# Constant products on TensorE ahead of nine waits in a two-batch transformer kernel

### What is the reference?

```
x = x + cross_attention0(layernorm(x), ctx)      # 16 heads of 8, softmax, output projection
x = x + expert_ffn0(layernorm(x))                # 8 experts computed, the best 2 weighted
x = x + cross_attention1(ctx, layernorm(x))      # the layer's own residual and layernorm
x = x + encoder_block(x)                         # rope self-attention, shared + routed FFN, rmsnorms
```

### What does the change do?

A table names nine steps and a number for each, 49 in all. In these steps PE first waits for the step's PSUM buffer, then issues that number of products of `identb` with four copies of itself (128 rows, 512 columns, bf16) into the buffer, and then waits for the data. The products' results are overwritten by the step. In all KT, QT and MTR steps, also those that issue no products, the two waits change places; XT changes only where it is in the table.

```
+KEPT_BUSY = {("MTR", 0, 0): 5, ("MTR", 0, 3): 2, ("XT", "n2", 1): 4, ("QT", 1, 1, 0): 14, ("MTR", 1, 5): 5, ("KT", 0, 0): 9,
+             ("KT", 0, 1): 3, ("MTR", 2, 0): 2, ("MTR", 2, 1): 5}
...
+            def keep_busy(step, ps):
+
+                moving = identb[:, :].unsqueeze(1).broadcast_to([P, 4, P])
+                for _ in range(KEPT_BUSY.get(step, 0)):
+                    mm(ps, identb[:, :], moving)
+
             def XTstep(step, kind, b):
 
+                if step in KEPT_BUSY:
+                    wait_free(misc, step)
+                    keep_busy(step, small_ps(step))
...
             def KT(step, b, u):
+                wait_free(ring, step)
+                keep_busy(step, ring_ps[ring.buf(step)][:, 0, :])
                 pe.wait_ge(*after("SPLITK", b))
-                wait_free(ring, step)
...
             def QT(step, layer, b, u):
 
+                wait_free(ring, step)
+                keep_busy(step, ring_ps[ring.buf(step)][:, 0, :])
                 pe.wait_ge(*after("SPLITQ_POOL" if (layer, b) in POOL_SPLITS else "SPLITQ", layer, b))
-                wait_free(ring, step)
...
                 b, g = divmod(i, GR)
+                wait_free(misc, step)
+                keep_busy(step, small_ps(step))
                 pe.wait_ge(*after_max(layer, i))
-                wait_free(misc, step)
```

### What does the profiler show before the change?

The page is one execution under the profiler, slowest core; times in us unless marked ns, Lnnn a source line. Parts: engine busy times, 40 slices in busy tenths (PEclk is TensorE's granted clock), DMA queues, the critical chain, the costliest instruction groups (busy, mean ns, idle before and its releaser), DMA issues.

```text
span 366.6 us, 5813 instructions
## 1 busy us (share of the span) xinstructions
PE 308.5 (84%) x2146; PEld 162.5 (44%) x2146; DVE 278.8 (76%) x703; ACT 203.0 (55%) x242; POOL 92.0 (25%) x144
## 2 busy tenths in 40 slices
PE   1679899999998996584877859889889999999990
PEld 0553565577685753572721114242223233745530
DVE  2886667643588968879799699897999851887985
ACT  3245658656664785346452646875779998501200
POOL 4322131010110364319825143911111020011001
PEclk9995889999999999567585587998999999999996
DMA  7910000000000000000000000000000000000000
GB/s 221 431 70 0 2 3 1 2 0 3 0 2 0 2 3 0 0 2 0 2 0 1 3 0 0 2 2 0 2 0 1 2 2 1 0 2 0 30 0 30
DMA packets 1900, 7.48 MB, mean 20 GB/s; under 512 B 208, under 2 KB 336, under 8 KB 1488
## 3 DMA queue, kind: packets, MB, share of 16 engines
q1 hardware_dynamic: 1872, 7.11, 5.2%
HBM read 6.58 MB, written 0.52 MB: 19 GB/s over the span
## 4 chain that ended last, share of the span: by engine, by line
PE 57%; DVE 21%; issue 10%; ACT 7%; POOL 3%; DMA 1%; POOLq 0%; SPq 0%; ACTq 0%; DVEq 0%
PE ring_ps L578 30%; PE out_ps L578 13%; DVE mx L1112 10%; PE ring_ps L674 3%; ACT pT L896 3%; PE misc_ps L578 2%; PE misc_ps L709 2%; ACT qT L880 2%; PE misc_ps L759 1%; ACT hid L924 1%; PE ring_ps L709 1%; DVE Z L960 1%; DVE X L1288 1%; PE misc_ps L595 1%; PE ring_ps L664 1%
## 5 line engine op out<-in xcount | busy, mean ns | idle before, releaser
L896 ACT ACTIVATE pT<-ring_ps 128x1024 f32<-128x1024 f32 (+1 forms) x96 | 94.5, 1025 | 35.3 <-PE ring_ps L578 33.2
L1112 DVE TENSOR_REDUCE mx<-ring_ps 128x2 f32<-128x1024 f32 (+1 forms) x96 | 99.5, 1076 | 13.9 <-PE ring_ps L578 13.1
L506 POOL TENSOR_TENSOR rstd<-var,consts 128x4 f32<-128x4 f32 x14 | 14.7, 1051 | 122.1 <-DVE var L982 62.0
L578 PE MATMUL ring_ps<-XT,f 128*128 128x512 f32 x96 | 44.8, 602 | 0.6 <-ACT hid L924 0.3
L578 PE MATMUL out_ps<-pT,V 128*32 128x512 f32 x256 | 39.8, 666 | 0.0
L545 POOL TENSOR_SCALAR pT<-pT 77x1024 f32<-77x1024 f32 x8 | 23.0, 2880 | 36.4 <-ACT pT L896 36.4
L578 PE MATMUL ring_ps<-f,hid 128*128 128x512 f32 (+1 forms) x96 | 31.8, 487 | 0.0
L578 PEld LDWEIGHTS ring_ps<-f0y,hid 128*128 128x128 f32 x256 | 29.7, 192 | 3.8 <-issue 3.1
L578 PE MATMUL ring_ps<-f0y,hid 128*128 128x128 f32 x256 | 30.9, 277 | 0.1
L578 PE MATMUL ring_ps<-qT,kT 51*128 51x512 bf16 x128 | 24.7, 412 | 6.9 <-DVE mx L1112 3.6
L1288 DVE SCALAR_TENSOR_TENSOR X<-ring_ps,gw,X 128x128 f32<-128x128 f32 x64 | 18.0, 344 | 16.1 <-PE ring_ps L578 15.9
(11 more groups left out here) (185 smaller groups left out, 459.1 us busy)
## 6 DMA issues: line engine op xcount, KB each, us to landing
f<-in_f SPq DMA_DIRECT2D x1, 1669.0 KB, 15.2
f<-in_f SPq DMA_DIRECT2D x1, 1028.0 KB, 8.4
f0y<-in_f0y SPq DMA_DIRECT2D x1, 1024.0 KB, 10.4
X<-in_x SPq DMA_DIRECT2D x2, 256.0 KB, 4.5
wb<-in_wb SPq DMA_DIRECT2D x1, 512.0 KB, 11.2
rows<-in_rows SPq DMA_DIRECT2D x1, 512.0 KB, 11.4
trig<-in_trig SPq DMA_DIRECT2D x1, 512.0 KB, 12.0
out<-ACC SPq DMA_DIRECT2D x2, 256.0 KB, 2.0
```

The costliest lines, as they stand in the source:

```text
L506: return pool.tensor_tensor(out, a, c, op)
L578: return nc.tensor.matmul(out, lhsT, rhs, start=start, stop=stop)
L896: nc.scalar.activation(probs_buf(layer, i, kt)[0:parts_, 2 * half:2 * half + 2, :], ring_ps[ring.buf(step)][0:parts_, :, :], ACT.Exp, scal ...
L1112: V_.tensor_reduce(dst, src, AX.X, ALU.max).then_inc(ring.read_sem(step), 1)
```

### What were the times without the change?

| what | value |
|---|---|
| median of three runs | 364.91 us |
| the three runs | 364.82, 364.91, 368.45 us |
| the profiled execution, its own time | 368.39 us |
| its span, first to last instruction | 366.6 us |
| mean granted TensorE clock in it | 0.884 |
| busy: PE, DVE, ACT, POOL | 308.5, 278.8, 203.0, 92.0 us |

### What was predicted before the run?

PE at half clock was taken to be mostly on the path (chain 57% PE, 21% DVE). Terms -2.6 - 0.7 - 1.3 - 1.3 = -5.9 us; the middle between 359.0 and 362.5 gave 360.5 us, range 356.0 to 367.0.

### Did it help?

New time over old: 0.9947, so faster.

The changed kernel takes 364.25 us in the median of 18 executions (360.94 to 367.85), the kernel before 364.91 in the median of 18 run beside it (363.08 to 368.98). The ratio is 0.9947, with a 95% interval from 0.9922 to 0.9972: half a per cent faster, where 1.2% was forecast.

A forecast was written before the change was run, and what follows sets the result against it.

The forecast's parts named there:

- the sum: Whole kernel: gains and losses added stretch by stretch against the profiled execution, -5.9 us together.
- the price of a product: Each added 512-column bf16 product on PE: 0.215 us at full clock, 0.425 at half, taken from SMAX pairs.
- 26 to 40 us: MTR 0 0's products fit the wait, later steps run faster, MTR 0 3's cost 0.43: -2.6 us (-3.8 to +0.85).
- 145 to 160 us: XT n2 1 costs 0.1, QT 1 1 0's products let QT run at full clock for -0.8: -0.7 us together.
- 165 to 184 us: MTR 1 5, KT 0 0, KT 0 1: products cost 0.65, faster KT and QT win more: -1.3 us (-1.45 to +2.8).
- The cover: At KT 0 0: its lateness is hidden at full clock, as KT 0 1 can't start before 177.4 us for DVE's sake.
- 190 to 210 us: MTR 2 0's two products bring the clock back for 3.0 us; half taken, -1.3 us (-3.0 to +0.5).
- 218 us: MTR 2 1's five products fit into 1.33 us or hide behind DVE's maxima: 0, to +0.8 us.
- From the profiled execution to the median: Other runs lie 3.5 us lower, the size of one stretch: 359.0 if all carries over, otherwise 362.5; middle taken, 360.5.
- the clock doesn't follow: Rival, whole kernel: falls aren't set by the program's waits alone, about a quarter of the gain stays: 364.0 us, chance 0.26.
- An overrun at QT 1 1 0: Rival: the fourteen products run at half clock, QT starts 2.2 us late; with other overruns 369.2 us, chance 0.10.
- The full gain: Rival: all stretches gain in full, -8.5 us from the median: 356.4 us, chance 0.10.

The follow-up runs named there:

- the seven places: Only the 42 products at the places other than MTR 0 0 and MTR 0 3, against the kernel before: ratio 0.9961, mean +0.7 us (366.57).
- the held first stretch: Only MTR 0 0's and MTR 0 3's products, plus two each ahead of SMAX 0 5 0 0 and SMAX 0 6 0 0, against before: 0.9910, mean -3.4 us.
- the run held on behind QT: Only XT n2 1's four and QT 1 1 0's fourteen products, plus eight ahead of SMAX 1 4 0 0, against before: 0.9982, mean -0.1 us.
- the run at 190 us: Only MTR 2 0's two products and fourteen ahead of five SMAX and ST steps at 187 to 195 us, against before: 0.9971, mean -0.6 us.

### Why was the prediction wrong?

The step that failed is the sum, in its terms of -0.7, -1.3 and -1.3 us for the stretches at 145, 165 and 190 us. Together they were -3.3; the seven places measured +0.7 alone and +0.1 beside the held first stretch, each with a standard error of 0.7. The first two terms counted what PE's faster rows win at one of DVE's waits and left the wait beside it as it was; the waits moved instead. In all ten profiles with QT 1 1 0's products DVE's wait ahead of the copy of QT 1 1 1 is gone (0.64 to 0.83 us in the ten without), and the one for the second maximum behind it is 1.34 to 1.62 us (0.47 to 0.62 without). In all six with KT 0 0's products the wait ahead of the copy of QT 2 0 1 is gone (0.70 to 1.46 us in the fourteen without), and the one ahead of the copy of KT 0 1 is 0.68 to 3.84 us (0.53 to 0.60 without). The third term needed the clock to come back behind MTR 2 0 and stay, which it did in one profile of seven. The mechanism of the first stretch and the price of a product held.

DVE's rows in all twenty profiles tell what each place wins by itself: the time between two of its instructions leaves out what was won or lost ahead of them. Gains are in us against the first profile of before, as mean, with lowest and highest in brackets:

| DVE, from and to (times of before) | forecast | profiles with the products there | without |
|---|---|---|---|
| 139 to 163 us, QT 1 1 0 | 0.7 | 0.0 (-0.7 to 1.3), 10 profiles | -0.2 (-0.5 to 0.1), 10 |
| 163 to 183 us, KT 0 0 | 1.3 | -0.1 (-1.7 to 1.5), 6 profiles | 0.2 (0.0 to 0.7), 14 |
| 183 to 211 us, MTR 2 0 | 1.3 | 0.4 (-0.4 to 2.6), 7 profiles | 0.1 (-0.3 to 0.5), 10 |
| 211 to 226 us, MTR 2 1 | 0 | -0.3 (-0.4 to -0.3), 7 profiles | 0.0 (-0.3 to 0.1), 13 |

The third row leaves out the three runs with products in the five waits ahead. With the products minus without, the four rows give about +0.3, -0.3, +0.3 and -0.3 (standard errors 0.2, 0.5, 0.4 and below 0.1): nothing together, as the means of the runs have it. The forecast gains of 1.3 do occur, each in a single profile: 1.5 us from 163 to 183 in the change at 360.78 us, and 2.6 from 183 to 211 in the run of MTR 2 0 and MTR 2 1 alone.

*The price of a product.* The forecast was 0.215 and 0.425 us. At the full clock five take 1.25 us and one 0.38 (two take 0.60), (1.25 - 0.60) / 3 = 0.217; at half clock five take 2.31 and two 1.03, (2.31 - 1.03) / 3 = 0.427.

*26 to 40 us.* Forecast -2.6; the pair of profiles shows 3.6 us of lead at 40 us and QT's 32 transposes in 1.96 us. Two things were left out. The clock falls again at 41 to 43 us, in five of the six profiles with MTR 0 0's products but without those of SMAX 0 5 and SMAX 0 6, and takes back 1.4 us where that fall lasts 3.4 us, and about 3.0 in the change's first profile, where it lasts 6.8. And the fall at 26 us can be missing without any product ahead of it, as in four of ten profiles. The mean over executions is -1.6; held on, -3.4. That the fall comes at a later place was in the prediction, as a rival; it was not in the sum.

*145 to 160 us.* XT n2 1 was priced at +0.1 (to +1.0). The clock had fallen at 140.7 us, ahead of its products; four took 1.89 us, and XT ended 1.8 us behind ACT's last normed tile (146.23 against 142.78 + 1.65 = 144.43). In the first profile of before that is 145.66 + 1.54 against the same tile's end at 146.7, 0.5 us: 1.3 lost. QT did what was forecast: the clock was whole when most of the fourteen ran (3.18 us, no overrun), 1.96 us in place of 3.60, and DVE's copy no longer waits. But PE then waits 2.2 us for that copy and 0.50 for ACT's normed tile ahead of XT n4 0, the clock falls at 157.8 us, and XT n4 0, QP 2 0 and KV (3.22 us) run at half clock. DVE's wait for the second maximum takes the gain. The clock is the smaller part of it: with the eight products in the wait for the copy (the run held on behind QT) those rows run at the full clock, and DVE's loss between the copy and that maximum goes from 0.85 us to 0.58. The rest stands at the full clock too, behind ACT's tile, which the prediction didn't follow. Where the 1.0 us between the means of these two runs comes from isn't shown. That the four of XT n2 1 are what eats the gain isn't borne out: the run without them is no better.

*165 to 184 us.* MTR 1 5's five came behind the release, as forecast, and ACT's exps ended at 169.56 + 3.75 = 173.3 (forecast 173.2). KT 0 0's nine ran at half clock from 173.4 to 177.4 (173.2 to 177.0 in the forecast's bound). The cover was wrong: I had let KT 0 1 wait for DVE's maximum until 177.4, but DVE was 1.5 us earlier by then, and that maximum was done at 175.05 + 0.75 = 175.8. So KT 0 0's data, there at 172.96, wait 4.2 us (0.4 of it for the buffer), and DVE waits 3.08 us for KT (0.60 before). The fast KT 0 1 and QT win 1.6 us back, of 2.5 lost. The gain at one place took the cover from the next. Over executions the three places cost 0.9 +- 0.9 us in the change (without them -2.4 against -1.5) and -0.1 alone; the sign of the mean stays open, and a gain of 1.3 is out of reach of either, though one profile has 1.5.

*190 to 210 us.* Half of 3.0 was a guess at a chance, not a price from a row. In the profile after, MTR 2 0's two products don't bring the clock back: it is 0.50 from 188.6 to 208.9 us, and DVE's wait is 3.08. Where the clock is up behind MTR 2 0 the price holds: the wait is 1.19 with five more waits filled, and 0.61 in the run of MTR 2 0 and MTR 2 1 alone. But that came in one of seven profiles with the two products, and in one of three with the five waits filled as well.

*218 us.* The forecast was nothing, up to +0.8. MTR 2 1's five ran at half clock in the profile after (2.31 us), and DVE loses 0.3 to 0.4 us in every profile that has them.

*From the profiled execution to the median.* I had put the 3.5 us between them on one of these stretches. The two further profiles of before show the fall at 27 us at 365.4 us as well, and the lead spread over 46, 190 and 247.7 us. So taking the middle between 359.0 and 362.5 had no ground in a single stretch.

*The rivals.* The first, that the clock doesn't follow, came nearest (364.0): the falls move, from 25.9 us in one profile of before to 27.3 and 27.5 in the others. The Trainium skill (TensorE: Matmul & The Clock Gate, Part 1) says that one kernel's clock comes up at another moment in another run; these profiles agree with it. The reason given for the rival was half right: nothing came of seven places, but at MTR 0 0 the products do their work in every profile. An overrun at QT 1 1 0 was seen only without XT n2 1's four, and then of 0.2 to 0.3 us, not 2.2. The full gain (356.4) came nowhere; the best mean, with other products, is 361.6.

*The signs.* Of those named for being right, three came in the profile after: no fall at 26 us, QT 1 1 in 1.96 us, and KT 0 1 with QT 2 0 in 2.85 us. The fourth, DVE's wait near 210 us, hardly moved (3.08). The three are about PE's rows, and PE's rows got faster without the end coming earlier.

What stays open: what sets where the clock falls and returns in one execution and not in another, on which much of each place's worth hangs.

### What carries over to other kernels?

Work that keeps a clock up pays where PE's own pace is on the path until the next place that holds it: follow each repaired stretch to the next wait, and fill that too or don't count the gain. A wait that is gone from one row has often moved to the next row of the same engine, so compare both. Seven products at two waits gave as much as 49 at nine in the mean, and four more at two short waits behind them gave twice as much. Ask of each wait whether the data or the buffer ends it: a product put behind a buffer's release delays, and cover worked out from the old profile is gone as soon as another part of the change moves the covering engine. And take several profiles where a kernel's times form groups: here one profile of the change loses its gain again behind 40 us, and another keeps it and wins 2.8 us more by the maxima at 210 us.

### What did the runs show of the hardware?

The granted clock had only the two values 0.5 and 1.0 in all profiles, and one kernel's executions differ in where it falls, with the same instructions. The times follow that in groups: the kernel before has many executions at a mean clock of 0.902 and 365 us, others at 0.893 and 367, 0.884 and 368.6. A higher mean clock is no measure by itself: the seven other places had 0.931 at 366 us. The prediction saw PE busy without a gap ahead of the returns of the clock; the clock didn't return behind every such stretch: in the run at 190 us it stayed at 0.50 from 195.5 to 209 us, with PE busy without a gap from 196.9 to 202.2 us, mostly in products of 77 or 51 rows.
